# Reworking SyncE's order, copying the keys' rest earlier, and issuing three loads from ScalarE, in a cross-attention and mixture-of-experts kernel

## The chip, the cores and the metric

The program runs on one core of a Trainium2 chip (trn2). The metric is device time in microseconds (us), the median of a few runs. One further execution was recorded by the profiler, and every row below comes from that execution. TensorE is PE in the rows, VectorE is DVE, ScalarE is ACT, GpSimd is POOL, SyncE is SP; SPq and ACTq are DMA instructions that SyncE and ScalarE issue.

## The reference

```python
def xattn(encoder_feature, decoder_feature, Wq, Wk, Wv, ...):      # 128 batches of 128 x 256
    q = decoder_feature @ Wq.T; k = encoder_feature @ Wk.T; v = encoder_feature @ Wv.T
    # 32 half-heads of 8 dims for q and k, 16 heads of 16 dims for v
    att = softmax(einsum('bhtd,bhnd->bhtn', q, k) / sqrt(8))
    att = att[:, :, 0] - lam * att[:, :, 1]
    return einsum('bhtn,bhnd->bhtd', att, v)

x = x + xattn(ctx_1024, layernorm(x), Wq, Wk, Wv, ...)
h = layernorm(x)
# 16 experts, top 2 by sigmoid score, weights normalized and times 2.5, and one shared expert
x = x + sum over the chosen experts of w * (silu(h @ w_gate[e]) * (h @ w_up[e])) @ w_down[e]
      + (silu(h @ ws_gate) * (h @ ws_up)) @ ws_down
```

## The kernel before, in words

The first stage does attention, the norms, the shared expert and the routing. The second stage runs 288 tiles of 128 rows through their experts. The change is in the first stage alone.

The first stage has 64 steps of two batches each, software-pipelined: in step `it` the engines do the attention of step `it`, the maxima of the scores of step b = it+1, the queries' and keys' bf16 parts of step k2 = n2 = it+2, the projections of step a = it+3, the norm of step xs = it+4, and, behind, the residual, second norm and shared expert of d = it-1 and r = it-2. Steps 4 to 57 are a hardware loop of two steps per turn; the rest are written out. Within a step each engine runs through 16 groups, k = 0 to 15, and `side` (TensorE) or the list of `if k == ...` (ScalarE, VectorE) hangs the other work on a group. GpSimd has one list per step without groups. Each engine executes its list in the order written, and semaphores tie the lists together.

The lines that matter here:

- TensorE, `both`: in group k four score matmuls of this step (L487, into `st_ps`) and four of the next step's for the maxima (L494, into `mx_ps`). In group 3 also `route` (L583), which writes the bank `M0` and therefore waits until ScalarE has copied the values out of it (L839, semaphore `a_v`). In groups 3 and 5 `gate_up` (L576).
- ScalarE: group k begins with the exponential of the scores (L826, `prob<-st_ps`). Group 2 also has `copy_max` (L798), group 3 the copy of the values (L839, `v_sb<-ms_ps`), group 4 the bf16 copy of the keys' rest (L849, from `k_rest` to `kp[:, 1]`), group 5 the tanh of the shared expert, group 7 the norm of x, group 15 the keys' copies (L888, L889).
- GpSimd, once per step in this order: `key_rest` (L1308, keys minus their first bf16 part, into `k_rest`), two residual parts (L1322, L1329), `norm_terms` (L1283, L1285, L1288) of xs, `split` (L1313, the third bf16 part of the keys, which waits for L849), and further down `norm_terms` of d, which waits for VectorE's statistics (L1021), then indirect stores (L1350, L1344), residual parts and the queries' `split`. `key_rest` of the next step follows the last indirect store.
- VectorE: a maximum reduction per group (L982), and between these the shared expert (L1026, L1029), the choice of two experts, the residual's statistics (L1019, L1021).
- SyncE: an order of DMA issues written out by hand. `put_parts` (L355) writes the bf16 parts of queries or keys to `stack_dram`, six copies each; `load_stacks(s, u, h)` (L362) reads them back as stacked operands, two loads each; `put_max` (L370) writes the maxima's rows into the stack; L407 loads the context, L423 the x for the residual (`x_res`), L427 the x for the norm (`x_in`).

Of the kernel before, what the change touches and what calls it, by code (L numbers as in the profile page):

```python
# [25 lines left out]
PARTS = 3  # L26
COPIES = 6
# [40 lines left out]
def program(nc, x, ctxT, lq1, lk1, lq2, lk2, wqT, wkT, wvT, gate_wT, w_gu, w_dn, ws_gu, ws_dn, out):  # L68
# [31 lines left out]
    with ExitStack() as st:  # L100
# [237 lines left out]
        def _(sp):  # L338
# [43 lines left out]
                sp.dma_start(w_dn_sb[:, :, :], w_dn).then_inc(d_dn, 16)  # L382

            def step(it):
                b, n2, xs = it.plus(1), it.plus(2), it.plus(4)
                p = it.par()
                if it.k is None and it.off in (NS - 1, NS):
                    load_experts(it.off - NS + 1)
                    if it.off == NS:
                        load_down()  # L390
                if b.is_in(0, NS):
                    wait(sp, p_st, NCH, it)
                    wait(sp, p_mx, NCH, b)
                    load_stacks(b, 1, 1)
                    load_stacks(b, 1, 0)
                if n2.is_in(0, NS):
                    wait(sp, g_qs, 1, n2, 1)
                    put_parts(n2, 0, qp, d_qw, Q_COPIES, range(PARTS))
                if it.is_in(0, NS):
                    put_max(it, 1)  # L400
                if n2.is_in(0, NS):
                    put_parts(n2, 0, qp, d_qw, Q_COPIES, range(PARTS, COPIES))
                    wait(sp, g_ks, 1, n2, 1)
                    put_parts(n2, 1, kp, d_kw, K_COPIES, range(COPIES))
                if xs.is_in(1, NS):
                    wait(sp, g_cl, 1, xs)
                    sp.dma_start(c_in[:, :, :],  # L407
                                 ctxT[bass.ds(xs.idx(), 1)].rearrange("g p k t -> (g p) k t")).then_inc(d_c, 16)
                if n2.is_in(0, NS):
                    wait(sp, p_st, NCH, it, NCH // 2)  # L410
                    wait(sp, p_mx, NCH, b, NCH // 2)
                    wait(sp, d_qw, PW_Q, n2, PW_Q)
                    wait(sp, d_kw, PW_K, n2, PW_K)
                    if n2.k is None and n2.off < 2:
                        sp.wait_ge(g_ones, n2.off + 1)
                    load_stacks(n2, 0, 1)
                if b.is_in(0, NS):
                    put_max(b, 0)
                if n2.is_in(0, NS):
                    load_stacks(n2, 0, 0)  # L420
                if b.is_in(0, NS):
                    wait(sp, g_x2, 4, it, 0)
                    sp.dma_start(x_res[1 - p][:, :, :],  # L423
                                 x_g[bass.ds(b.idx(), 1)].rearrange("g p u d -> (g p) u d")).then_inc(d_res[1 - p], 16)
                if xs.plus(1).is_in(1, NS):
                    wait(sp, a_n1, 2, xs, 2)
                    sp.dma_start(x_in[:, :, :],  # L427
                                 x_g[bass.ds(xs.plus(1).idx(), 1)].rearrange("g p u d -> (g p) u d")).then_inc(d_x, 16)

            steps(sp, step)  # L430

# [353 lines left out]
        def _(act):  # L785
# [9 lines left out]
            def copy_max(s, u):  # L795
                wait(act, p_mT, 2, s, u + 1)
                wait(act, d_m[u], MR, s)
                nc.scalar.activation(mxT[u][:, :], TO.bitcast(BF16)[0:2 * SUB, 0:P], ACT.Copy).then_inc(a_mT, 1)  # L798
# [16 lines left out]
            def step(it):  # L815
                a, b, k2, d, xs, r = it.plus(3), it.plus(1), it.plus(2), it.plus(-1), it.plus(4), it.plus(-2)
                do_a, do_b, do_k, do_c, do_d, do_xs, do_r = (s.is_in(0, NS) for s in (a, b, k2, it, d, xs, r))
                for k in range(NCH):
# [14 lines left out]
                        copy_out(d, 3)  # L833
                    if k == 2 and do_c:
                        copy_max(it, 1)
                    if k == 3 and do_b:
                        wait(act, p_v, 1, b, 1)
                        wait(act, p_pv, NCH, it)
                        nc.scalar.activation(v_sb[b.par()][:, :].rearrange("p (u h d) -> p u h d", u=2,  # L839
                                                                              h=HEADS)[:, :, :, 0:DH],  # L840
                                             M0[:, :].rearrange("p (u h d) -> p u h d", u=2, h=HEADS),
                                             ACT.Copy).then_inc(a_v, 1)
                    if k == 4 and do_r:
                        wait(act, p_lg, 1, r, 1)
                        wait(act, v_rt, RT, r)
                        nc.scalar.activation(ez[:, :, 0], M0[:, 0:2 * E], ACT.Exp, scale=-1.0).then_inc(a_e, 1)
                    if k == 4 and do_k:
                        wait(act, g_kr, 1, k2, 1)
                        nc.scalar.activation(kp[:, 1, :], k_rest[:, :], ACT.Copy).then_inc(a_kb, 1)  # L849
                    if k == 5 and do_c:  # L850
                        copy_out(it, 0)
                    if k == 5 and do_r:
# [9 lines left out]
                    if k == 7 and do_xs:  # L862
                        wait(act, d_x, 16, xs, 16)
                        wait(act, p_xT, 1, xs)
                        norm(xs, x_in, mv1, nb1, xn, g_nb1, a_n1)
                    if k == 11 and do_b:
                        copy_max(b, 0)
                    if k == 11 and do_a:
# [357 lines left out]
        def _(gp):  # L1226
# [126 lines left out]
            def step(it):  # L1353
# [3 lines left out]
                    key_rest(k2)  # L1357
                if do_d:
                    residual(d, 2)
                if do_xs:  # L1360
                    norm_terms(xs, mv1, nb1, ve1, v_s1, g_ve1, g_r1, g_nb1)
                if do_k:
                    split(k2, k_rest, kp, a_kb, g_ks)
                if do_d:
                    residual(d, 3)
                if do_a:
# [102 lines left out]
```

## Time and profile before

| | |
|---|---|
| median of 3 runs | 2256.83 us (2256.3 to 2265.62) |
| the profiled execution | 2249.22 us |
| its span, first to last instruction | 2247.5 us |
| mean granted TensorE clock | 0.972 |
| first stage | about 0 to 1,700 us: 64 steps |
| one step in the middle | 25.35 us (route at 900.73 to route at 926.08 us) |

The profiled execution's own time is 1.7 us above its span. It is 7.6 us below the median of the runs.

### The profile page before, as it was taken

The numbers are of one execution on the slowest core, as the hardware profiler recorded it, in microseconds if no ns is written. First come the engines' busy times: TensorE is split into PE (matmuls) and PEld (weight loads), VectorE is DVE, ScalarE is ACT, GpSimd is POOL, SyncE is SP. The second block draws the span as 40 slices with busy tenths as digits, with TensorE's granted clock in tenths as the row PEclk, the third lists the DMA queues.
The fourth block names the chain that finished last, engine by engine and source line by source line (L and its number), as shares of the span: only waits on it lengthen the run. The fifth ranks groups of instructions, "written<-read, shape, count | busy, mean of one in ns | idle before, by whom it ended". The sixth has DMA issues, their size and how long they took to land.

```text
span 2247.5 us, 76469 instructions
## 1 busy us (share of the span) xinstructions
PE 2021.7 (90%) x20840; PEld 1405.2 (63%) x20840; DVE 1584.5 (71%) x4623; ACT 1426.2 (63%) x3511; POOL 1446.2 (64%) x2183
## 2 busy tenths in 40 slices
PE   4999999999999999999999999999977988889996
PEld 3666665566656566656656566666546877768775
DVE  3777777777777777778777777778765655546554
ACT  2777777777777777777776777777763444434443
POOL 4466777767677676767676767767664555545554
PEclk8899999999999999999999999999987999999999
DMA  5997777777777777777777777878846777667774
GB/s 133 222 225 192 187 195 190 178 189 184 191 190 184 186 194 185 185 183 182 191 193 178 184 188 190 194 181 216 228 173 180 223 214 214 199 178 220 220 223 127
DMA packets 616921, 432.05 MB, mean 192 GB/s; under 512 B 447811, under 2 KB 562634, under 8 KB 616400
## 3 DMA queue, kind: packets, MB, share of 16 engines
q1 hardware_dynamic: 556528, 319.91, 58.3%
q0 software_dynamic: 32256, 84.47, 11.8%
q10 hardware_dynamic: 28000, 26.03, 3.8%
q8 instruction: 64, 1.05, 0.2%
q14 instruction: 73, 0.60, 0.1%
HBM read 234.59 MB, written 197.72 MB: 192 GB/s over the span
## 4 chain that ended last, share of the span: by engine, by line
PE 67%; DVE 15%; issue 10%; ACT 3%; DMA 2%; SPq 1%; POOL 1%; DVEq 1%; another core or an unknown queue 1%; ACTq 0%; POOLq 0%
PE mx_ps L494 11%; PE o_ps L527 7%; DVE mx L982 6%; PE ms_ps L778 5%; PE o_ps L538 5%; PE ms_ps L555 5%; PE mx_ps L557 4%; PE mx_ps L555 4%; PE ms_ps L576 4%; PE st_ps L756 3%; PE mx_ps L556 3%; PE ms_ps L583 3%; PE st_ps L487 3%; PE ms_ps L556 3%; PE ms_ps L557 2%
## 5 line engine op out<-in xcount | busy, mean ns | idle before, releaser
L982 DVE TENSOR_REDUCE mx<-mx_ps 128x4 f32<-128x512 f32 x1024 | 686.3, 685 | 300.4 <-PE mx_ps L494 294.2
L826 ACT ACTIVATE prob<-st_ps 128x512 f32<-128x512 f32 x1024 | 604.5, 598 | 357.8 <-PE st_ps L487 353.5
L494 PE MATMUL mx_ps<-stacks 48*128 48x128 bf16 x4096 | 396.7, 221 | 67.6 <-DVE mx L982 33.8
L487 PE MATMUL st_ps<-stacks 50*128 50x128 bf16 x4096 | 394.9, 220 | 0.0
L494 PEld LDWEIGHTS mx_ps<-stacks 48*128 48x128 bf16 x4096 | 230.9, 95 | 228.6 <-issue 105.9
L527 PE MATMUL o_ps<-prob,v_sb 128*32 128x256 f32 x4096 | 331.6, 396 | 0.8 <-ACT prob L826 0.4
L1344 POOL DMA_INDIRECT rows_dram<-rowt,posi x256 | 253.7, 991 | 67.6 <-issue 64.3
L555 PE MATMUL ms_ps<-e_lo 128*128 128x256 f32 x768 | 264.7, 345 | 18.1 <-issue 11.1
L923 ACT ACTIVATE rows_T<-st_ps 128x256 fp32r<-128x256 f32 x288 | 111.7, 388 | 192.2 <-PE st_ps L756 137.3
L487 PEld LDWEIGHTS st_ps<-stacks 50*128 50x128 bf16 x4096 | 229.8, 95 | 2.5 <-issue 1.5
L1413 POOL DMA_INDIRECT sums_dram<-stacks x144 | 141.7, 984 | 130.4 <-DVE stacks L1220 70.2
L1417 POOL DMA_INDIRECT out<-stacks x144 | 141.7, 984 | 121.7 <-issue 62.6
L556 PE MATMUL ms_ps<-e_lo 128*128 128x256 f32 x768 | 219.7, 286 | 0.0
L557 PE MATMUL ms_ps<-e_lo 128*128 128x256 f32 x768 | 219.2, 285 | 0.0
L555 PE MATMUL mx_ps<-e_hi,rows_T 128*128 x576 | 192.3, 334 | 27.7 <-DVE prob L1213 25.6
L555 PEld LDWEIGHTS ms_ps<-e_lo 128*128 128x128 f32 x768 | 147.6, 192 | 97.2 <-issue 69.9
L1207 DVE TENSOR_TENSOR rows_lo<-st_ps,rows_T 128x256 fp32r<-128x256 f32 x288 | 121.1, 421 | 95.5 <-issue 51.1
L1220 DVE SCALAR_TENSOR_TENSOR stacks<-ms_ps,stacks 128x256 f32<-128x256 f32 x288 | 138.6, 481 | 67.2 <-PE ms_ps L778 49.0
L778 PE MATMUL ms_ps<-w_dn_sb,v_sb 128*128 x576 | 176.3, 388 | 1.0 <-DVE stacks L1220 0.4
L1350 POOL DMA_INDIRECT base_dram<-base_t,posi x128 | 139.1, 1087 | 53.1 <-issue 47.9
L538 PE MATMUL o_ps<-ident,oT 128*128 128x128 f32 x1024 | 169.6, 289 | 0.4 <-issue 0.4
L557 PE MATMUL mx_ps<-e_hi,rows_lo 128*128 x576 | 165.0, 286 | 0.0
(155 smaller groups left out, 4694.4 us busy)
## 6 DMA issues: line engine op xcount, KB each, us to landing
stack_dram<-w_dn_sb SPq DMA_DIRECT2D x768, 128.0 KB
stacks<-stack_dram SPq DMA_DIRECT2D x512, 192.0 KB
stacks<-rows_dram SPq DMA_DIRECT2D x288, 130.0 KB
w_dn_sb<-in_x SPq DMA_DIRECT2D x64, 256.0 KB
w_dn_sb<-in_ctxT SPq DMA_DIRECT2D x64, 256.0 KB
x_res<-in_x SPq DMA_DIRECT2D x64, 256.0 KB
stacks<-sums_dram SPq DMA_DIRECT2D x78, 128.0 KB
stacks<-base_dram SPq DMA_DIRECT2D x76, 128.0 KB
```

The lines of the kernel that those rows point to most:

```text
L487: return pe.matmul(st_ps[k % 2][:, i * P:(i + 1) * P], k_st[p][64 * h:64 * h + KROWS, u, j, :], q_st[p][64 * h:64 * h + KROWS, u, j, :], s ...
L494: return pe.matmul(mx_ps[k % 2][:, i * P:(i + 1) * P], q_st[p][64 * h:64 * h + ROWS, u, j, :], k_st[p][64 * h:64 * h + ROWS, u, j, :], sta ...
L527: mm = pe.matmul(OT[SLOT * g:SLOT * (g + 1), gg * SW:(gg + 1) * SW], v_sb[s.par()][:, (u * HEADS + 2 * c + i) * SLOT:(u * HEADS + 2 * c + ...
L538: mm = pe.transpose(out_ps, src, ident[:, :])
L555: pe.matmul(out_ps, rnd(still[0]), rnd(moving[0]), start=start, stop=False)
L556: pe.matmul(out_ps, rnd(still[0]), rnd(moving[1]), start=False, stop=False)
L557: return pe.matmul(out_ps, rnd(still[1]), rnd(moving[0]), start=False, stop=stop)
L778: pe.matmul(eo_ps[t.off % 2][:, 0:D], hid_T[t.off % 4][:, :], w_dn_sb[:, bass.ds(down, 1), :].rearrange("p e n -> p (e n)"), start=True, s ...
L826: nc.scalar.activation(prob[k % 4][:, :], st_ps[k % 2][:, :], ACT.Exp, scale=float(HALF) ** -0.5).then_inc(a_exp, 1)
L982: v.tensor_reduce(mx[:, u, c * CHUNK:(c + 1) * CHUNK], mx_ps[k % 2][:, :].rearrange("p (c n) -> p c n", c=CHUNK), AX.X, ALU.max).then_inc( ...
L1344: g.indirect_dma_start(rows_dram[k][:, :], bass.IndirectOffsetOnAxis(ap=posi[p][:, u, k:k + 1], axis=0), rowt[p][:, u, :], None).then_inc( ...
L1413: g.indirect_dma_start(sums_dram[:, :], bass.IndirectOffsetOnAxis(ap=row[:, C_NEXT:C_NEXT + 1], axis=0), sums, None, bounds_check=N_FIRST ...
```

## The change

SyncE's step now issues all six copies of the queries' parts at once, where three stood before and three behind `put_max(it, 1)`. Both pairs of `load_stacks(n2, 0, ...)` stand ahead of `put_max(b, 0)`, where one stood before it and one behind. The three loads of context, `x_res` and `x_in` leave SyncE and stand in ScalarE's list: `x_in` in group 8, `x_res` in group 10, the context in group 14 (the order of the `if`s in the text puts them behind group 7's norm; each runs in its own group). Each keeps its wait. ScalarE's copy of the keys' rest goes from group 4 to the end of group 2. GpSimd's `split` of the keys goes ahead of `norm_terms` of xs.

```diff
@@ SyncE
                 if n2.is_in(0, NS):
                     wait(sp, g_qs, 1, n2, 1)
-                    put_parts(n2, 0, qp, d_qw, Q_COPIES, range(PARTS))
+                    put_parts(n2, 0, qp, d_qw, Q_COPIES, range(COPIES))
                 if it.is_in(0, NS):
                     put_max(it, 1)
                 if n2.is_in(0, NS):
-                    put_parts(n2, 0, qp, d_qw, Q_COPIES, range(PARTS, COPIES))
                     wait(sp, g_ks, 1, n2, 1)
                     put_parts(n2, 1, kp, d_kw, K_COPIES, range(COPIES))
-                if xs.is_in(1, NS):
-                    wait(sp, g_cl, 1, xs)
-                    sp.dma_start(c_in[:, :, :], ...
...
                     load_stacks(n2, 0, 1)
+                    load_stacks(n2, 0, 0)
                 if b.is_in(0, NS):
                     put_max(b, 0)
-                if n2.is_in(0, NS):
-                    load_stacks(n2, 0, 0)
-                if b.is_in(0, NS):
-                    wait(sp, g_x2, 4, it, 0)
-                    sp.dma_start(x_res[1 - p][:, :, :], ...
-                if xs.plus(1).is_in(1, NS):
-                    wait(sp, a_n1, 2, xs, 2)
-                    sp.dma_start(x_in[:, :, :], ...
@@ ScalarE
                     if k == 2 and do_c:
                         copy_max(it, 1)
+                    if k == 2 and do_k:
+                        wait(act, g_kr, 1, k2, 1)
+                        nc.scalar.activation(kp[:, 1, :], k_rest[:, :], ACT.Copy).then_inc(a_kb, 1)
                     if k == 3 and do_b:
...
-                    if k == 4 and do_k:
-                        wait(act, g_kr, 1, k2, 1)
-                        nc.scalar.activation(kp[:, 1, :], k_rest[:, :], ACT.Copy).then_inc(a_kb, 1)
...
+                    if k == 8 and xs.plus(1).is_in(1, NS):
+                        wait(act, a_n1, 2, xs, 2)
+                        act.dma_start(x_in[:, :, :], ...).then_inc(d_x, 16)
+                    if k == 10 and do_b:
+                        wait(act, g_x2, 4, it, 0)
+                        act.dma_start(x_res[b.par()][:, :, :], ...).then_inc(d_res[b.par()], 16)
+                    if k == 14 and xs.is_in(1, NS):
+                        wait(act, g_cl, 1, xs)
+                        act.dma_start(c_in[:, :, :], ...).then_inc(d_c, 16)
@@ GpSimd
                 if do_d:
                     residual(d, 2)
+                if do_k:
+                    split(k2, k_rest, kp, a_kb, g_ks)
                 if do_xs:
                     norm_terms(xs, mv1, nb1, ve1, v_s1, g_ve1, g_r1, g_nb1)
-                if do_k:
-                    split(k2, k_rest, kp, a_kb, g_ks)
```

## Rows read from the trace of the kernel before

**Rows 1.** The page: busy time, share of the span and instructions of each engine.

```profile
PE 2021.7 (90%) x20840; PEld 1405.2 (63%) x20840; DVE 1584.5 (71%) x4623; ACT 1426.2 (63%) x3511; POOL 1446.2 (64%) x2183
```

**Rows 2.** Waits: who waited for whom; us in total, times, longest us.

```profile
POOL ve L1283 <- DVE mv L1021: 136.7, 62, 4.6
...
PEld ms_ps L583 <- ACT v_sb L839: 55.1, 57, 1.2
...
PE mx_ps L494 <- DMA stacks<-stack_dram: 6.3, 1, 6.3
...
PE mx_ps L494 <- DMA stacks<-mxT: 1.7, 3, 1.1
```

**Rows 3.** Timeline, TensorE: start us, us, instructions, idle before and its releaser.

```profile
900.73 1.07 PE L583 MATMUL ms_ps<-gw_sb,h2T 128*128 128x16 f32 x8 [0.77 <-ACT v_sb L839]
...
926.08 1.06 PE L583 MATMUL ms_ps<-gw_sb,h2T 128*128 128x16 f32 x8 [0.42 <-ACT v_sb L839]
...
951.34 1.06 PE L583 MATMUL ms_ps<-gw_sb,h2T 128*128 128x16 f32 x8 [0.76 <-ACT v_sb L839]
```

**Rows 4.** Timeline, ScalarE: groups 10, then 2 to 5, then 3.

```profile
910.18 0.60 ACT L826 ACTIVATE prob<-st_ps 128x512 f32<-128x512 f32 x1 [0.93 <-PE st_ps L487]
...
924.79 0.27 ACT L798 ACTIVATE mxT<-o_ps 64x128 bf16<-64x128 bf16 x1 [0.93 <-PE o_ps L543]
924.97 0.58 ACT L826 ACTIVATE prob<-st_ps 128x512 f32<-128x512 f32 x1
925.44 0.58 ACT L839 ACTIVATE v_sb<-ms_ps 128x512 f32<-128x512 f32 x1
...
928.11 0.63 ACT L849 ACTIVATE w_dn_sb<-k_rest 128x512 bf16<-128x512 f32 x1
...
950.20 0.60 ACT L826 ACTIVATE prob<-st_ps 128x512 f32<-128x512 f32 x1 [1.28 <-PE st_ps L487]
```

**Rows 5.** Timeline, GpSimd: two steps.

```profile
912.05 0.24 POOL L1283 TENSOR_SCALAR ve<-mv 128x2 f32<-128x2 f32 x1 [2.21 <-DVE mv L1021]
...
924.16 1.16 POOL L1308 TENSOR_TENSOR k_rest<-w_dn_sb 128x512 f32<-128x512 f32 x1
...
928.93 1.16 POOL L1313 TENSOR_TENSOR w_dn_sb<-k_rest,w_dn_sb 128x512 bf16<-128x512 f32 x1 [0.65 <-ACT w_dn_sb L849]
...
949.61 1.16 POOL L1308 TENSOR_TENSOR k_rest<-w_dn_sb 128x512 f32<-128x512 f32 x1
```

**Rows 6.** Timeline, VectorE, between the route and the statistics.

```profile
905.03 0.69 DVE L982 TENSOR_REDUCE mx<-mx_ps 128x4 f32<-128x512 f32 x1 [0.28 <-PE mx_ps L494]
...
911.60 0.18 DVE L1021 BATCH_NORM_AGGREGATE mv<-bs 128x2 f32<-128x6 f32 x1 [0.15 <-DVE bs L1019]
```

**Rows 7.** Timeline, all engines, a step of the start.

```profile
29.87 1.16 POOL L1308 TENSOR_TENSOR k_rest<-w_dn_sb 128x512 f32<-128x512 f32 x1 [1.10 <-ACT w_dn_sb L889]
...
31.06 0.63 ACT L849 ACTIVATE w_dn_sb<-k_rest 128x512 bf16<-128x512 f32 x1 [0.78 <-POOL k_rest L1308]
...
31.60 0.61 ACT L861 ACTIVATE e_lo<-w_dn_sb 128x512 fp32r<-128x512 f32 x1
```

**Rows 8.** Waits, SyncE's own.

```profile
SPq L284 <- ACT mxT L798: 144.6, 79, 3.1
SPq L284 <- POOL w_dn_sb L1313: 141.1, 56, 4.8
```

**Rows 9.** Single lines' DMA issues: ns min/median/max, first and last start us.

```profile
L355 SPq DMA_DIRECT2D stack_dram<-w_dn_sb x768: 3/522/4832, 28.8 to 1618.7; - x192
...
L427 SPq DMA_DIRECT2D w_dn_sb<-in_x x63: 379/385/586, 19.1 to 1553.0; - x63
...
L917 ACTq DMA_DIRECT2D stacks<-base_dram x68: 344/345/380, 1715.1 to 1958.9; - x68
```

**Rows 10.** Windows of two steps: length, busy time per engine, granted clock, DMA share.

```profile
466.80:492.20 25.40, 23.87 (x278) 15.33 (x276) 20.23 (x59) 18.64 (x43) 17.86 (x30) 1.00 0.75 189
492.20:519.10 26.90, 24.84 (x276) 15.95 (x276) 19.21 (x59) 18.49 (x42) 18.14 (x30) 0.94 0.72 177
```

More of the change, by code:

```diff
@@ L384, in step @@
             def step(it):
-                b, n2, xs = it.plus(1), it.plus(2), it.plus(4)
-                p = it.par()
+                b, n2 = it.plus(1), it.plus(2)
                 if it.k is None and it.off in (NS - 1, NS):
@@ L401, in step @@
                 if n2.is_in(0, NS):
-                    put_parts(n2, 0, qp, d_qw, Q_COPIES, range(PARTS, COPIES))
                     wait(sp, g_ks, 1, n2, 1)
                     put_parts(n2, 1, kp, d_kw, K_COPIES, range(COPIES))
-                if xs.is_in(1, NS):
-                    wait(sp, g_cl, 1, xs)
-                    sp.dma_start(c_in[:, :, :],
-                                 ctxT[bass.ds(xs.idx(), 1)].rearrange("g p k t -> (g p) k t")).then_inc(d_c, 16)
                 if n2.is_in(0, NS):
@@ L416, in step @@
                     load_stacks(n2, 0, 1)
+                    load_stacks(n2, 0, 0)
                 if b.is_in(0, NS):
                     put_max(b, 0)
-                if n2.is_in(0, NS):
-                    load_stacks(n2, 0, 0)
-                if b.is_in(0, NS):
-                    wait(sp, g_x2, 4, it, 0)
-                    sp.dma_start(x_res[1 - p][:, :, :],
-                                 x_g[bass.ds(b.idx(), 1)].rearrange("g p u d -> (g p) u d")).then_inc(d_res[1 - p], 16)
-                if xs.plus(1).is_in(1, NS):
-                    wait(sp, a_n1, 2, xs, 2)
-                    sp.dma_start(x_in[:, :, :],
-                                 x_g[bass.ds(xs.plus(1).idx(), 1)].rearrange("g p u d -> (g p) u d")).then_inc(d_x, 16)
             steps(sp, step)
@@ L865, in step @@
                         norm(xs, x_in, mv1, nb1, xn, g_nb1, a_n1)
+                    if k == 8 and xs.plus(1).is_in(1, NS):
+                        wait(act, a_n1, 2, xs, 2)
+                        act.dma_start(x_in[:, :, :],
+                                      x_g[bass.ds(xs.plus(1).idx(), 1)].rearrange("g p u d -> (g p) u d")).then_inc(d_x, 16)
+                    if k == 10 and do_b:
+                        wait(act, g_x2, 4, it, 0)
+                        act.dma_start(x_res[b.par()][:, :, :],
+                                      x_g[bass.ds(b.idx(), 1)].rearrange("g p u d -> (g p) u d")).then_inc(d_res[b.par()], 16)
+                    if k == 14 and xs.is_in(1, NS):
+                        wait(act, g_cl, 1, xs)
+                        act.dma_start(c_in[:, :, :],
+                                      ctxT[bass.ds(xs.idx(), 1)].rearrange("g p k t -> (g p) k t")).then_inc(d_c, 16)
                     if k == 11 and do_b:
```

## The prediction

> **What bounds the kernel now.** I read the busy line first, then the waits, then two steps of the timeline on each engine. The busy line shows TensorE at 90% and the other three near 63 to 71% [rows 1]: TensorE is the engine to fill, so an edit pays only where it shortens what TensorE waits for. The waits name that. TensorE waits 57 times for ScalarE's copy of the values before it may route (L839), once in almost every step, 55.1 us in all [rows 2]. It waits for loads of stacks only 6.3 + 1.7 = 8.0 us in the whole run [rows 2]. The timeline gives the length of a step, from route to route: 926.08 - 900.73 = 25.35 us, then 951.34 - 926.08 = 25.26 us [rows 3].
>
> What lies just ahead of the route matters most here. In group 3 of ScalarE the exponential starts at 924.97, the copy of the values at 925.44, and the route at 926.08 [rows 4, 3]: 0.47 and then 0.64 us between starts. GpSimd meanwhile runs `key_rest` from 924.16 for 1.16 us, to 925.32, and in the next step from 949.61 to 950.77 [rows 5]. So the keys' rest is ready only after ScalarE has begun exponential 3 (924.97 and 950.20 [rows 4]). The copy of it (L849) stands at 928.11 in group 4, nearly 3 us later, where nothing holds it up.
>
> **The copy of the keys' rest.** This edit carries the forecast. ScalarE executes in order; behind the copy in its new place stand exponential 3, the values' copy, and TensorE's route. All of these now wait for `key_rest`. A step of the start shows the pattern already: `key_rest` starts at 29.87, ends at 31.03, the copy starts at 31.06 after 0.78 us idle, and ScalarE's next instruction starts at 31.60 [rows 7]. That is 0.03 us to the copy and 0.54 from the copy to what follows. The route then comes 0.03 + 0.54 + 0.47 + 0.64 = 1.68 us after the end of `key_rest`: at 925.32 + 1.68 = 927.00 in place of 926.08, 0.92 us late, and in the next step at 950.77 + 1.68 = 952.45 in place of 951.34, 1.11 us late.
>
> Does that repeat in every step, or only once? It repeats if `key_rest` hangs on the route of the step before. It does: the route at 900.73 is followed by the shared expert's matmuls and by VectorE, which waits for TensorE still at 905.03 and ends its statistics at 911.60 + 0.18 = 911.78 [rows 6]; GpSimd has then been idle for 2.21 us for these statistics and begins its norm terms at 912.05 [rows 5]. From there GpSimd works through its list (norm terms, indirect stores, residual) to the end of `key_rest` at 925.32. So from route to end of `key_rest` it is 925.32 - 900.73 = 24.59 us, and in the next step 950.77 - 926.08 = 24.69. The wait for the statistics is no accident of this step: 62 times, 136.7 us, 2.2 us each [rows 2]. With the copy ahead of the route the ring is closed: route, VectorE's statistics, GpSimd's list, `key_rest`, copy, exponential 3, values' copy, route. Its length is 24.59 + 1.68 = 26.27 and 24.69 + 1.68 = 26.37 us against 25.35 and 25.26 now: +0.92 and +1.11, mean +1.02 us a step. A late route shifts everything in the ring alike, so no slack absorbs it. TensorE's wait is recorded 57 times, and some 61 of the 64 steps have all parts of the ring (I leave out the first and the last): 61 x 1.02 = 62 us.
>
> Bounds of this term. Below: exponential 3 needs the scores anyway, TensorE falls behind by the same amount, and the values' copy may follow exponential 3 with less distance; without the 0.54 us in which the copy occupies ScalarE the step would grow by 0.48 us, 29 us in all. Above: GpSimd's times vary from step to step (its wait for the statistics is 2.2 us in the mean and 4.6 at most [rows 2]); such lateness is hidden now by the copy's late place and then not. A step in five late by 4.6 - 2.2 = 2.4 us would be 12 x 2.4 = 29 us more: 91 us. I take 62, because rows 5 and rows 7 give each of its parts in this very pattern.
>
> **GpSimd's `split` ahead of the norm terms.** It waits 0.65 us for the copy now [rows 5]; with the early copy it won't. But behind it GpSimd waits 2.21 us for VectorE anyway, so the 0.65 us goes into that wait: nothing gained. If the norm of x came to wait for these norm terms, it would be by one `split`, 1.16 us a step; the norm stands four groups later, some 6 us, so I take nothing.
>
> **The copy's leaving group 4** frees 0.63 us of ScalarE there [rows 4]. ScalarE is idle before other exponentials (0.93 and 1.28 us for TensorE [rows 4]): nothing.
>
> **SyncE's order.** SyncE waits 144.6 us for the maxima's copies and 141.1 for the keys' `split` [rows 8], 1.8 and 2.5 us each time: it is not short of time there. Three more part copies ahead of `put_max(it, 1)` cost 3 x 0.522 = 1.57 us of issue [rows 9], which fits into the 1.83 us that it waits there on average (144.6/79). The queries' parts go out earlier and stacks sooner; TensorE has waited 8.0 us for stacks in the whole run [rows 2], so 8 us is the most that this can bring. One `load_stacks` more ahead of `put_max(b, 0)` is two issues, near 1 us at the same price; if the maxima's row then came late by as much in every step, that would be 64 us; TensorE's waits for that row come to 1.7 us in the whole run [rows 2], so I take nothing for both.
>
> **The loads on ScalarE.** SyncE is freed of three issues of which one has a price, 0.385 us; ScalarE pays three, and its own issues elsewhere cost 0.345 us [rows 9], so about 1.04 us a step. Group 10 begins with 0.93 us idle [rows 4], and ScalarE (the fourth column, behind TensorE, its weight loads and VectorE) is busy 18.64 us of a step's 25.40 [rows 10]. The cover is the idle time before its exponentials. If all of it were gone, 61 x 1.04 = 63 us, on other groups than the route's. The bound from the other side is that SyncE's time, 3 x 0.385 = 1.16 us a step, is returned in full: 71 us. I take nothing, as SyncE waits 286 us in these two rows alone [rows 8].
> The Trainium skill, "DMA: Bandwidth & Descriptors", section "Issuing engines are not separate DMA queues", says that DMAs started by different engines run on the same 16 DMA engines and that starting them from several saves the sequencer's time alone. By it these three moves do nothing beyond 0.39 us of sequencer each; rows 8 agree so far that such time is not what SyncE lacks.
>
> **The sum.** The profiled execution took 2249.22 us; 2249.22 + 62 = 2311. The median of the runs shown is 7.6 us above that execution, so the forecast of the median is 2311 + 8 = 2319 us.
>
> **Rivals.** *More low clock.* The granted clock, 1.00 for 2.4 GHz, fell in some steps towards its lower level, 1.2 GHz: the window from 492.20 has 0.94 in the mean and takes 26.90 us, where the one before has 1.00 and 25.40 [rows 10], 1.5 us for one fall. The route's wait grows from some 0.7 to 1.7 us; if a longer stop let the clock fall in 15 more steps, one in four, that is 15 x 1.5 = 22 us on top: 2341. For it: the wait that grows is TensorE's most regular one. Against: the falls shown are rare (the mean clock of the page is 0.972), though that wait stands in nearly every step.
> The Trainium skill, "TensorE: Matmul & The Clock Gate", Part 1, says that activity releases the throttle and idleness brings it back; the rows show the two levels, and no row tells whether 1 us more of idle is enough.
>
> *No change.* The route's delay is taken up elsewhere: `key_rest` ends 0.9 us or more sooner once `split` and SyncE's order no longer hold anything, so that the copy is ready by the end of group 2 (it must end by 924.97 - 0.54 - 0.03 = 924.40, so 0.92 us sooner). That gives 2257. Against: the 2.21 us that GpSimd waits in the middle [rows 5] swallow whatever it gains ahead of it.
>
> *Faster.* One mechanism: SyncE's 1.16 us, given back in each step, bring stacks and maxima sooner, TensorE's first groups start sooner, and with them the statistics and `key_rest`, by more than the 0.92 to 1.11 us from which it decides. Half of 1.16 us in 61 steps is 35 us: 2222. For it: SyncE is the one engine that serves all stacks. Against: the 8 us that TensorE waits for its loads.
>
> **How the numbers follow.** The ring as forecast has 0.73, with a range of its own by the bounds of its term: 2249 + 29 + 8 = 2286 to 2249 + 91 + 8 = 2348; more low clock 0.15; no change 0.08; faster 0.04. The range given is 2286 to 2352: the ring's own, and a little above it for the low clock together with a few late steps. It leaves out the 0.12 of no change and faster. A change of 0.5%, 11 us, is about what a measurement of this kernel tells from none. The chance of slower is 0.73 + 0.15 = 0.88, of the same 0.08, of faster 0.04.
>
> **What would show it.** In the profile after: the copy of the keys' rest starts 0.03 us after the end of `key_rest`, with idle time before it, and a new row of waits, ScalarE for GpSimd's `k_rest`, some 60 times. Exponential 3 and the values' copy follow without a pause. Route to route 26.3 us. TensorE's wait for the values' copy some 1 us longer each time. GpSimd's wait for the statistics still there, and longer by what `split` no longer waits; SyncE's wait for `split` shorter. Wrong would be the forecast if `key_rest` ended before group 2 on ScalarE, if GpSimd no longer waited for the statistics, or if steps grew with the copy's wait at nothing; then SyncE's or ScalarE's new issues are to be looked at.

## The result and the profile after

The changed kernel takes 2415.56 us (median, 2403.91 to 2418.75) against 2258.78 us for the kernel before in the same comparison: 1.0689 times as long, 95% interval 1.0644 to 1.0734. The forecast was 2319 us. The direction was right and the loss was two and a half times as large: 157 us where 62 had been worked out.

The profiled execution took 2403.91 us, its span is 2402.2, 154.7 us more than before, and the mean granted clock is 0.930 against 0.972. The page of the changed kernel, first its busy line, then the chain that ended last (shares of the span by engine; "issue" is time in which an engine waited for nothing that the profile shows):

```profile
PE 2110.0 (88%) x20840; PEld 1450.2 (60%) x20840; DVE 1587.2 (66%) x4623; ACT 1450.5 (60%) x3511; POOL 1443.2 (60%) x2183
...
PE 37%; issue 22%; POOL 18%; DVE 13%; ACT 4%; DMA 2%; SPq 2%; POOLq 1%; another core or an unknown queue 1%; DVEq 1%; ACTq 0%
```

The same chain of the kernel before:

```profile
PE 67%; DVE 15%; issue 10%; ACT 3%; DMA 2%; SPq 1%; POOL 1%; DVEq 1%; another core or an unknown queue 1%; ACTq 0%; POOLq 0%
```

GpSimd has gone from 1% of the chain to 18%: the end of the program now hangs on it. TensorE executes the same 20,840 matmuls and is busy 88 us longer [rows 1], which is what a lower clock looks like. The waits of the changed kernel (us in total, times, longest) answer to [rows 2]:

```profile
POOL ve L1280 <- DVE mv L1018: 142.3, 64, 4.6
...
PEld ms_ps L568 <- ACT v_sb L827: 127.5, 61, 5.3
...
ACT w_dn_sb L823 <- POOL k_rest L1305: 71.8, 59, 3.9
```

The new row is the third: ScalarE's copy of the keys' rest waits for GpSimd in 59 steps. TensorE's wait for the values' copy has risen from 55.1 to 127.5 us, and GpSimd's wait for the statistics is still there. One step in the timeline (start us, us, instructions, idle before and its releaser), GpSimd, then ScalarE, then TensorE, with the same matmuls of the kernel before in the fence behind:

```profile
921.04 1.16 POOL L1305 TENSOR_TENSOR k_rest<-w_dn_sb 128x512 f32<-128x512 f32 x1
...
922.23 0.63 ACT L823 ACTIVATE w_dn_sb<-k_rest 128x512 bf16<-128x512 f32 x1 [1.91 <-POOL k_rest L1305]
922.77 0.58 ACT L811 ACTIVATE prob<-st_ps 128x512 f32<-128x512 f32 x1
923.24 0.59 ACT L827 ACTIVATE v_sb<-ms_ps 128x512 f32<-128x512 f32 x1
...
923.88 1.07 PE L568 MATMUL ms_ps<-gw_sb,h2T 128*128 128x16 f32 x8 [1.90 <-ACT v_sb L827]
...
925.21 1.01 PE L523 MATMUL o_ps<-ident,oT 128*128 128x128 f32 x4
...
926.70 1.08 PE L512 MATMUL o_ps<-prob,v_sb 128*32 128x256 f32 x8
927.70 1.64 PE L561 MATMUL ms_ps<-h2T,ws_gu_sb 128*128 128x256 f32 x4
```

```profile
927.41 0.66 PE L538 MATMUL o_ps<-ident,oT 128*128 128x128 f32 x4
...
928.32 0.64 PE L527 MATMUL o_ps<-prob,v_sb 128*32 128x256 f32 x8
928.89 1.13 PE L576 MATMUL ms_ps<-h2T,ws_gu_sb 128*128 128x256 f32 x4
```

Read the first fence downwards: `key_rest` ends at 922.20, the copy starts 0.03 later, exponential 3 0.54 after that, the values' copy 0.47, the route 0.64: 1.68 us, digit for digit as forecast. Then read TensorE's last three lines against the second fence. The same work takes 1.01 in place of 0.66, 1.08 in place of 0.64, 1.64 in place of 1.13 us: just behind the stop of 1.90 us TensorE runs slowly, from 925.21 to 929.34. Four consecutive steps of the changed kernel, from route to route (length; busy time of TensorE, its weight loads, VectorE, ScalarE, GpSimd; granted clock, DMA share, GB/s):

```profile
895.98:923.88 27.90, 25.05 (x276) 15.89 (x276) 19.74 (x58) 18.92 (x41) 17.89 (x30) 0.94 0.73 170
923.88:951.70 27.82, 25.09 (x277) 16.07 (x277) 19.80 (x58) 18.87 (x41) 17.95 (x30) 0.94 0.75 171
951.70:980.55 28.85, 26.46 (x277) 16.75 (x277) 19.74 (x58) 18.91 (x41) 17.89 (x30) 0.88 0.70 166
980.55:1006.85 26.30, 23.56 (x277) 15.32 (x277) 19.74 (x58) 18.87 (x41) 17.94 (x30) 1.00 0.76 181
```

The last of the four has the clock at 1.00 and takes 26.30 us: the forecast's 26.3. The others have 0.94 or 0.88 and take 1.5 to 2.5 us more, with VectorE, ScalarE and GpSimd busy as long as ever.

To see how much each part weighs I cut the ring into three in 55 steps of each trace (the third to the 57th): from the route to the end of VectorE's statistics, from there to the end of `key_rest`, from there to the next route. "Stop" is TensorE's idle time ahead of the route. A step counts as slowed when the first stretch is over 11.8 us; undisturbed it is mostly 11.05 to 11.14.

```
mean us              step   stop  route-stat.  stat.-rest  rest-route  slowed
before              25.45   0.58     11.27       13.67        0.52      6 of 55
after               28.10   1.78     12.75       13.67        1.69     46 of 55
```

The step grew by 2.65 us: 1.17 between `key_rest` and the route (the ring as forecast), nothing in GpSimd's list, and 1.48 between route and statistics (the clock). The trace's own record of the granted clock agrees: it goes to the lower level in 6 of these steps before and in 46 after. Times 55 the two parts are 64 us and 81 us, 146 of the 154.7 us; the rest lies in the steps at both ends.

### The profile page after: what moved, and what is told of

The parts are those of the page before. It is cut to its first block, busy times and chain, and to the rows that moved or that the text cites. A ratio compares the mean times of both kernels' runs of the same rounds, so it can differ in the third digit from the quotient of the medians.

```text
span 2402.2 us, 75913 instructions
## 1 busy us (share of the span) xinstructions
PE 2110.0 (88%) x20840; PEld 1450.2 (60%) x20840; DVE 1587.2 (66%) x4623; ACT 1450.5 (60%) x3511; POOL 1443.2 (60%) x2183
## 3 DMA queue, kind: packets, MB, share of 16 engines
q10 hardware_dynamic: 71616, 75.85, 11.8%
## 4 chain that ended last, share of the span: by engine, by line
PE 37%; issue 22%; POOL 18%; DVE 13%; ACT 4%; DMA 2%; SPq 2%; POOLq 1%; another core or an unknown queue 1%; DVEq 1%; ACTq 0%
POOL rows_dram L1341 6%; PE ms_ps L561 5%; PE ms_ps L763 5%; PE mx_ps L542 4%; PE mx_ps L479 4%; PE mx_ps L540 4%; DVE mx L979 3%; PE ms_ps L568 3%; PE st_ps L741 3%; POOL k_rest L1305 3%; PE o_ps L512 3%; PE mx_ps L541 3%; PE o_ps L523 2%; POOL att L1319 2%; POOL mv L1282 2%
## 5 line engine op out<-in xcount | busy, mean ns | idle before, releaser
L479 PE MATMUL mx_ps<-stacks 48*128 48x128 bf16 x4096 | 417.4, 229 | 57.7 <-DVE mx L979 20.4
L472 PE MATMUL st_ps<-stacks 50*128 50x128 bf16 x4096 | 415.2, 228 | 0.8 <-ACT prob L811 0.8
L479 PEld LDWEIGHTS mx_ps<-stacks 48*128 48x128 bf16 x4096 | 244.9, 99 | 233.5 <-issue 121.7
L512 PE MATMUL o_ps<-prob,v_sb 128*32 128x256 f32 x4096 | 351.7, 417 | 0.7 <-ACT prob L811 0.4
L472 PEld LDWEIGHTS st_ps<-stacks 50*128 50x128 bf16 x4096 | 243.5, 98 | 3.4 <-ACT prob L811 1.7
L1319 POOL TENSOR_TENSOR att<-o_sc 128x128 f32<-128x128 f32 x256 | 118.0, 461 | 144.6 <-DVE o_sc L1000 143.1
L561 PE MATMUL ms_ps<-h2T,ws_gu_sb 128*128 128x256 f32 x512 | 187.9, 502 | 0.0
L523 PE MATMUL o_ps<-ident,oT 128*128 128x128 f32 x1024 | 180.0, 302 | 0.5 <-issue 0.4
```

What stands on the lines that cost most here:

```text
L472: return pe.matmul(st_ps[k % 2][:, i * P:(i + 1) * P], k_st[p][64 * h:64 * h + KROWS, u, j, :], q_st[p][64 * h:64 * h + KROWS, u, j, :], s ...
L479: return pe.matmul(mx_ps[k % 2][:, i * P:(i + 1) * P], q_st[p][64 * h:64 * h + ROWS, u, j, :], k_st[p][64 * h:64 * h + ROWS, u, j, :], sta ...
L512: mm = pe.matmul(OT[SLOT * g:SLOT * (g + 1), gg * SW:(gg + 1) * SW], v_sb[s.par()][:, (u * HEADS + 2 * c + i) * SLOT:(u * HEADS + 2 * c + ...
L523: mm = pe.transpose(out_ps, src, ident[:, :])
L561: mm = pe.matmul(M1[:, k * SW:(k + 1) * SW], ws_gu_sb[:, h, k * HID:(k + 1) * HID], h2T[:, h, :], start=(h == 0), stop=(h == DK - 1))
```

## The experiments

The theory after the result: the copy ahead of exponential 3 closes the ring (some 60 us), and the longer stop of TensorE that comes with it makes the clock fall in most steps (some 90 us); the other parts cost nothing. The rivals: SyncE's order or ScalarE's DMA issues carry what the ring doesn't; or the stretch behind the route is longer for another reason than the clock. Ratios are against the kernel before on the same chip.

**The copy alone.** The kernel before with ScalarE's copy moved and `split` ahead of the norm terms.

```diff
                     if k == 2 and do_c:
                         copy_max(it, 1)
+                    if k == 2 and do_k:
+                        wait(act, g_kr, 1, k2, 1)
+                        nc.scalar.activation(kp[:, 1, :], k_rest[:, :], ACT.Copy).then_inc(a_kb, 1)
...
-                    if k == 4 and do_k:
-                        wait(act, g_kr, 1, k2, 1)
-                        nc.scalar.activation(kp[:, 1, :], k_rest[:, :], ACT.Copy).then_inc(a_kb, 1)
...
+                if do_k:
+                    split(k2, k_rest, kp, a_kb, g_ks)
                 if do_xs:
                     norm_terms(xs, mv1, nb1, ve1, v_s1, g_ve1, g_r1, g_nb1)
-                if do_k:
-                    split(k2, k_rest, kp, a_kb, g_ks)
```

> The kernel before with only two parts of the change: the copy of the keys' rest at the end of group 2, and split ahead of the norm terms. SyncE's order and the three loads stay as before. Theory (the copy closes the ring over GpSimd, and the longer stop ahead of the route lets TensorE's clock fall in most steps): everything of the change is in these two edits, 2415 us like the full change, 2400 to 2430; route 1.69 us after the end of key_rest, step mean 28.1 us, from route to the end of the statistics 12.6 us in most steps against 11.1 before. Rival (the ring gives only the forecast 62 us, and what came beyond it belongs to SyncE's order or to ScalarE's new DMA issues): 2310 to 2340 us, steps near 26.4 us.

Measured: 2403.81 us, 1.0630 (1.0580 to 1.0680). Steps 28.18 us, route 1.69 us behind `key_rest`, 49 of 55 steps slowed. The two edits carry the loss; the interval overlaps that of the full change, so nothing is shown to be left for the rest of it.

**SyncE's order and the loads, without the copy.** The full change with copy and `split` back at their old places.

```diff
-                    if k == 2 and do_k:
-                        wait(act, g_kr, 1, k2, 1)
-                        nc.scalar.activation(kp[:, 1, :], k_rest[:, :], ACT.Copy).then_inc(a_kb, 1)
...
+                    if k == 4 and do_k:
+                        wait(act, g_kr, 1, k2, 1)
+                        nc.scalar.activation(kp[:, 1, :], k_rest[:, :], ACT.Copy).then_inc(a_kb, 1)
...
+                if do_xs:
+                    norm_terms(xs, mv1, nb1, ve1, v_s1, g_ve1, g_r1, g_nb1)
                 if do_k:
                     split(k2, k_rest, kp, a_kb, g_ks)
-                if do_xs:
-                    norm_terms(xs, mv1, nb1, ve1, v_s1, g_ve1, g_r1, g_nb1)
```

> The full change with the copy of the keys' rest back in group 4 and split back behind the norm terms: what is left is SyncE's order and the three loads on ScalarE's queue. Theory: nothing, 2259 us within 0.5% (2248 to 2270), steps of 25.35 us. Rival (these parts cost what the ring doesn't explain, 2415 - 2311 - 8 = some 95 us): 2350 us, and the clock falls here too. A third possibility, a gain from SyncE's freed time: below 2248 us.

Measured: 2294.70 us, 1.0147 (1.0099 to 1.0196). A miss between theory and rival: 37 us that I had put at nothing, and mostly not by the clock: it falls in 11 of 55 steps against 6, three of the 11 being the long steps that follow. In the profiled execution the first route comes at 128.66 us against 113.96 before, and three of the later steps take 31.53, 29.40 and 30.96 us; each follows a step in which GpSimd is some 2 us late. In the first of these steps TensorE stands idle 3.59 us for a row of the maxima (DMA issues of SyncE; then TensorE):

```profile
653.66 1.72 SPq L362 DMA_DIRECT2D stacks<-stack_dram  x4
655.56 1.30 SPq L370 DMA_DIRECT2D stacks<-mxT  x2
...
661.75 0.26 PE L479 MATMUL mx_ps<-stacks 48*128 48x128 bf16 x1 [3.59 <-DMA stacks<-mxT]
```

The row (`put_max`, L370) is issued at 655.56, behind both pairs of `load_stacks` (L362), where one pair stood ahead of it before.

**The two halves of that.** SyncE's order alone, with the loads where they were, and the loads alone, with SyncE's order otherwise as before.

```diff
-                    put_parts(n2, 0, qp, d_qw, Q_COPIES, range(PARTS))
+                    put_parts(n2, 0, qp, d_qw, Q_COPIES, range(COPIES))
...
-                    put_parts(n2, 0, qp, d_qw, Q_COPIES, range(PARTS, COPIES))
...
                     load_stacks(n2, 0, 1)
+                    load_stacks(n2, 0, 0)
                 if b.is_in(0, NS):
                     put_max(b, 0)
-                if n2.is_in(0, NS):
-                    load_stacks(n2, 0, 0)
```

That is the order; the loads alone are the three `dma_start` of the change, taken from SyncE and added on ScalarE.

```diff
-                if xs.plus(1).is_in(1, NS):
-                    wait(sp, a_n1, 2, xs, 2)
-                    sp.dma_start(x_in[:, :, :], ...
...
+                    if k == 8 and xs.plus(1).is_in(1, NS):
+                        wait(act, a_n1, 2, xs, 2)
+                        act.dma_start(x_in[:, :, :], ...
```

> The kernel before with SyncE's new order alone (all six copies of the queries' parts ahead of the second row of maxima, both stack loads ahead of the first row); the three loads stay on SyncE at their places. Theory (order_and_loads was 37 us slower; there TensorE waited for the maxima's row after each late step of GpSimd, because SyncE issues that row now behind its waits): all of it is the order, 2285 to 2305 us. Rival (the loads on ScalarE, which then collide with SyncE's transfers): 2258 us within 0.5%.

> The kernel before with the three loads alone moved to ScalarE's queue. Theory (they cost ScalarE time in which it waits anyway, and SyncE's freed time isn't lacking): 2258 us within 0.5%. Rival (they are what costs in order_and_loads): 2285 to 2305 us.

Measured: 2267.04 us, 1.0033 (1.0004 to 1.0061) for the order, 2269.60 us, 1.0053 (1.0031 to 1.0075) for the loads. Neither the theory (all in the order) nor the rival: each costs 8 to 10 us, and together they cost 37. TensorE's waits for a row of the maxima came to 1.7 us in the whole run before [rows 2]; here they are, first with the order alone, then with the loads alone, then with both:

```profile
PE mx_ps L492 <- DMA stacks<-mxT: 5.4, 5, 2.1
...
PE mx_ps L482 <- DMA stacks<-mxT: 10.4, 4, 3.6
...
PE mx_ps L479 <- DMA stacks<-mxT: 26.0, 9, 4.1
```

The rise of these waits is about half of the first loss and most of the other two. With the loads alone the row is issued at its old place, so the order of the issues can't be all that makes it late. Alone, either edit shows its waits mainly in the first steps (first route at 119.6 and 124.1 us against 114.0 before), but the full change, which has both edits, has its first route at 113.0 us and waits 2.6 us for such rows. What makes the two cost more together isn't settled.

**The copy behind the values.** The full change, the copy of the keys' rest one place later than the copy that TensorE waits for.

```diff
                         copy_max(it, 1)
-                    if k == 2 and do_k:
-                        wait(act, g_kr, 1, k2, 1)
-                        nc.scalar.activation(kp[:, 1, :], k_rest[:, :], ACT.Copy).then_inc(a_kb, 1)
                     if k == 3 and do_b:
...
                                              ACT.Copy).then_inc(a_v, 1)
+                    if k == 3 and do_k:
+                        wait(act, g_kr, 1, k2, 1)
+                        nc.scalar.activation(kp[:, 1, :], k_rest[:, :], ACT.Copy).then_inc(a_kb, 1)
```

> The full change, but ScalarE's copy of the keys' rest stands in group 3 behind the copy of the values: still earlier than before, no longer ahead of exponential 3, the values' copy and the route. Theory (only what stands behind the copy matters): the ring is open, 2259 us within 0.7% (2243 to 2275); the copy starts near 0.5 us after the values' copy and waits little or nothing. Rival (an earlier copy, and the earlier split and key parts that follow from it, cost by themselves): 2290 us or more.

Measured: 2261.08 us, 1.0025 (0.9992 to 1.0059). The ring is open, rest to route 0.51 us, 9 steps slowed. The copy (L830) follows the values' copy (L824) at once:

```profile
935.54 0.58 ACT L824 ACTIVATE v_sb<-ms_ps 128x512 f32<-128x512 f32 x1
936.02 0.62 ACT L830 ACTIVATE w_dn_sb<-k_rest 128x512 bf16<-128x512 f32 x1
```

Its place in ScalarE's list, ahead of exponential 3 and the values' copy or behind them, is worth 154 us. And with the copy this early, hence `split` and the key parts too, SyncE's order and the loads cost nothing that can be told from no change: their 37 us appear only with the copy and `split` at their old places.

**Work in the stop.** The full change, TensorE computes half of the shared expert's first product twice in group 3.

```diff
+                    if k == 3:
+                        gate_up(0)
                     mm = gate_up(k // 2 - 1)
```

> The full change, and TensorE computes the gate half of the shared expert twice in group 3 (same result written twice): 1.1 us of additional matmuls that lie in the 1.4 to 1.9 us in which it otherwise stands idle ahead of the route. The ring stays: the route can't start before the values' copy. Theory (about 60 us of the loss are the ring, and about 90 us are low clock after the stop): the stop shrinks to 0.3 to 0.8 us, the clock stays at 1.00 in most steps, from route to statistics is 11.1 us again, steps 26.5 us, in all 2315 to 2345 us in spite of more work on TensorE. Rival (the 1.5 us more from route to statistics come from VectorE's or ScalarE's order, not from the clock): 2415 us or slower, and the granted clock near 0.93 as in the full change or the 12.6 us still there.

Measured: 2357.99 us, 1.0428 (1.0378 to 1.0478): 58 us faster than the full change with more work on TensorE, and outside of what was expected. The windows and the routes that begin them tell why (window rows as above; routes with the stop ahead):

```profile
899.91 0.51 PE L568 MATMUL ms_ps<-gw_sb,h2T 128*128 128x16 f32 x3 [1.03 <-ACT v_sb L829]
927.36 0.40 PE L568 MATMUL ms_ps<-gw_sb,h2T 128*128 128x16 f32 x2 [0.48 <-ACT v_sb L829]
```

```profile
899.91:927.36 27.45, 25.93 (x280) 16.94 (x280) 19.72 (x58) 18.85 (x41) 17.91 (x30) 0.94 0.74 173
927.36:953.75 26.39, 24.40 (x281) 16.07 (x281) 19.75 (x58) 18.86 (x41) 17.94 (x30) 1.00 0.77 180
```

The ring is unchanged (1.69 us), the stop was shortened by 0.85 us, not 1.1, to 0.5 and 1.0 us by turns, and the clock still falls in 24 of 55 steps, 22 of them behind a stop of 1.0 and the other two behind longer ones. Where the stop is 0.5 us the step takes 26.4 us, the ring's own length. That the time goes down when TensorE does more rules out that VectorE's or ScalarE's order makes the stretch long.

**A stop without GpSimd.** The kernel before with one, then two further activations ahead of exponential 3.

```diff
+        spare = [sb(f"spare{i}", [P, 512]) for i in range(2)]      # range(1) in the first
...
+                        for tile in spare if k == 3 else []:
+                            nc.scalar.activation(tile[:, :], st_ps[k % 2][:, :], ACT.Exp,
+                                                 scale=float(HALF) ** -0.5)
                         nc.scalar.activation(prob[k % 4][:, :], st_ps[k % 2][:, :], ACT.Exp,
```

> The kernel before, nothing of the change, with one additional activation on ScalarE directly ahead of exponential 3 (the same exponential into a spare tile that nobody reads; about 0.48 us). It makes TensorE stand idle about 0.5 us longer ahead of the route, without any wait for GpSimd. Theory (the length of TensorE's stop ahead of the route sets how often the clock falls, and whatever delays the values' copy is added to the step): steps longer by 0.48 us, 61 x 0.48 = 29 us, and some falls more, as the stop is then 0.8 to 1.3 us, between that of before (0.3 to 0.8) and that of the full change (1.4 to 1.9): 2287 us without falls more, up to 2340 with one in half of the steps. Rival (the low clock belongs to something else in the change): 2287 us and 6 falls as before.

> As exp3_plus1 with two such activations, about 1.0 us: TensorE's stop ahead of the route is then 1.3 to 1.8 us, about as long as in the full change. Theory: steps longer by 1.0 us, 58 us in all, and a fall of the clock in most steps, some 50 x 1.5 to 2 = 75 to 100 us: 2390 to 2415 us, granted clock near 0.93, 12.6 us from route to statistics. Rival (the low clock needs something else of the change, the copy's wait for GpSimd or the other edits): 2316 us with few falls.

Measured: 2328.97 us, 1.0325 (1.0266 to 1.0383), and 2374.71 us, 1.0520 (1.0468 to 1.0573). The first lies in the theory's range, though the clock falls more often than in the half of the steps that its upper end took; the second lies 15 us below what the theory gave, and 59 us above the rival (its profiled execution, 2390.6 us, is the slowest of its runs). Nothing of the change is in these kernels and ScalarE waits for `k_rest` only once, as before, yet 41 and 46 of 55 steps are slowed. What they share with the full change is the stop:

```
kernel               stop   slowed      step
values_first        -0.13    2 of 55    24.41
rest_early_alone    -0.03    1 of 55    24.62
before               0.58    6 of 55    25.45
fill_pe              0.93   24 of 55    27.14
exp3_plus1           1.09   41 of 55    26.83
exp3_plus2           1.58   46 of 55    27.72
after                1.78   46 of 55    28.10
```

(Means in us. A stop below 0 is the modelled end of a matmul past the start of the next. The first two kernels follow.) A mean hides what a single step does, so here are the same 55 steps of all fourteen kernels, each step sorted by its own stop, with the number in which the record of the granted clock goes to the lower level:

```
stop                 falls
up to 0.6 us         5 of 390
0.6 to 0.9          39 of 134
0.9 to 1.2          42 of 55
1.2 and more       164 of 191
```

**The rest earlier.** The full change with `key_rest` ahead of GpSimd's last two indirect stores, and the kernel before with this one edit alone.

```diff
-                if do_k:
-                    key_rest(k2)
...
                 if do_c:
                     residual(it, 1)
+                if do_a:
+                    key_rest(a)
                 if do_r:
                     if not last:
                         scatter(r, 1, 0)
```

> The full change, with GpSimd's key_rest moved ahead of its last two indirect stores, into the end of the step before: it ends some 2.3 us sooner, so that the copy of the keys' rest at the end of group 2 finds it ready. Theory: the ring over GpSimd is open, and what the copy still costs is its own 0.54 us on ScalarE ahead of exponential 3, as one additional activation does: within 15 us of exp3_plus1, 2290 to 2340 us, and no idle time of ScalarE for k_rest. Rival (the place of the copy costs nothing once its wait is gone): 2259 us.

> The kernel before with one edit: GpSimd's key_rest ahead of its last two indirect stores, as in rest_early; ScalarE's copy stays in group 4, split, SyncE's order and the loads as before. rest_early was 54 us faster than before, where some loss was expected, and this asks which edit gave that. Theory (GpSimd's two indirect stores run at the start of a step, at the same time as results of TensorE come 1.3 to 2.5 us late; with key_rest between, they come later): nearly all of the gain is here, 2200 to 2220 us, and the copy of the maxima in group 2 no longer waits 0.9 us for TensorE. Rival (the early copy, or SyncE's order together with it, gives the gain): 2250 to 2262 us.

Measured: 2204.33 us, 0.9779 (0.9729 to 0.9829), and 2209.80 us, 0.9787 (0.9750 to 0.9825). The first was a miss, 86 us below the theory's lower end and 55 below the rival: opened in this way, the ring leaves no price of the copy, and the kernel is faster than before. The second tells that the copy has no part in that: the order of GpSimd does it. In the kernel with the one edit (ScalarE; then GpSimd):

```profile
923.88 0.62 ACT L826 ACTIVATE prob<-st_ps 128x512 f32<-128x512 f32 x1
924.36 0.28 ACT L798 ACTIVATE mxT<-o_ps 64x128 bf16<-64x128 bf16 x1
924.73 0.60 ACT L826 ACTIVATE prob<-st_ps 128x512 f32<-128x512 f32 x1
925.22 0.59 ACT L839 ACTIVATE v_sb<-ms_ps 128x512 f32<-128x512 f32 x1
```

```profile
922.77 1.17 POOL L1308 TENSOR_TENSOR k_rest<-w_dn_sb 128x512 f32<-128x512 f32 x1
924.08 0.99 POOL L1344 DMA_INDIRECT rows_dram<-rowt,posi  x1
925.38 0.97 POOL L1344 DMA_INDIRECT rows_dram<-rowt,posi  x1 [0.30 <-issue]
```

Before, the copy of the maxima had stood 0.93 us idle for TensorE's `o_ps` [rows 4]; here it follows exponential 2 at once, so all behind it, the values' copy too, comes sooner and the route's stop is gone. That is one half of it. In the 55 steps before, this copy waits in 26, and in 26 others exponential 3 waits 1.3 us for TensorE's scores instead (950.20 in [rows 4]); the stop behind these is 0.79 us, behind the others 0.41, and all 6 falls of the clock lie behind the longer ones. With the edit the copy waits in 2 steps and exponential 3 in 10. The two indirect stores lie later in the step than before. That they held up TensorE's signals fits these two waits, but exponential 0 starts as long behind its matmuls as before (1.42 against 1.48 us in the median), and no run changes the stores alone: it stays open.

**The values first.** The kernel before, ScalarE's copy of the values ahead of exponential 3.

```diff
+                    if k == 3 and do_b:
+                        wait(act, p_v, 1, b, 1)
+                        wait(act, p_pv, NCH, it)
+                        nc.scalar.activation(v_sb[b.par()][:, :]...,
+                                             ACT.Copy).then_inc(a_v, 1)
                     if do_c:
                         wait(act, p_st, NCH, it, k + 1)
...
-                    if k == 3 and do_b:
-                        wait(act, p_v, 1, b, 1)
...
```

> The kernel before, with ScalarE's copy of the values ahead of exponential 3 in place of behind it. Theory (TensorE's stop ahead of the route is on the path of every step): the route can start up to 0.47 us sooner, the stop goes from a mean of 0.58 to about 0.1 us, 57 x 0.45 = 25 us less: 2232 us, and no fall of the clock any more, 6 x 1.5 = 9 us: 2223 to 2235 us. Rival (exponential 3 is needed as much as the values' copy, or TensorE is held elsewhere): 2250 to 2265 us.

> The full change with key_rest early and, on ScalarE, the copy of the values ahead of exponential 3, so both edits that were faster alone (54 and 66 us). Theory (both take away the same stop of TensorE ahead of the route, which is 0.0 us in most steps of either): they don't add, 2180 to 2205 us. Rival (they take away different waits): 2130 to 2160 us.

Measured: 2191.75 us, 0.9706 (0.9646 to 0.9767), and, with the full change and the early rest, 2202.75 us, 0.9768 (0.9732 to 0.9803). The first beats both kernels, by more than its theory said: steps 24.41 us, 1.04 us shorter, though the stop ahead of the route was only 0.58 us in the mean. By the three stretches, the route comes 0.85 us sooner after the end of `key_rest` (0.33 us ahead of it in place of 0.52 behind), of which the stop is 0.58 + 0.13 = 0.71, and the stretch behind the route gives 11.27 - 11.05 = 0.22; my estimate had set the first at 0.45. ScalarE, then TensorE, in one step:

```profile
915.60 0.28 ACT L798 ACTIVATE mxT<-o_ps 64x128 bf16<-64x128 bf16 x1
915.76 0.60 ACT L826 ACTIVATE v_sb<-ms_ps 128x512 f32<-128x512 f32 x1
917.19 0.60 ACT L833 ACTIVATE prob<-st_ps 128x512 f32<-128x512 f32 x1 [0.83 <-PE st_ps L487]
...
917.37 0.96 PE L583 MATMUL ms_ps<-gw_sb,h2T 128*128 128x16 f32 x8
```

The values' copy no longer stands behind exponential 3, which still waits for scores (0.81 us in 35 of 55 steps): the swap takes out that wait as well as the 0.47 us that I had counted, and the route follows with no idle time ahead of it. The second is as its theory had it: both edits take away the same stop and don't add.

## Why the prediction was right and wrong

**The ring** was right in mechanism and size. `key_rest` ends after exponential 3 could begin; the copy, placed ahead of it, waits in 59 steps; the route comes 1.69 us behind `key_rest` in nearly every step; GpSimd's list from the statistics to `key_rest` takes 13.67 us as before. Forecast 1.02 us a step, measured 1.17 in the mean: the difference comes from three steps in which GpSimd is some 2 us late, which had been hidden (0.99 without them). `copy_after_values` opens the ring and takes the whole loss away.

**The step that failed** is the rival of the low clock, and with it the sum. The mechanism stood there (a longer stop ahead of the route lets the clock fall), but I priced it at 15 falls of 1.5 us, 22 us, gave it 0.15, and left it out of the likeliest case. It is 46 falls in 55 steps, 12.75 - 11.27 = 1.48 us in the mean over all steps, 81 us. The error was to read the 6 falls before as rare accidents: the stop was some 0.8 us in about half of the 55 steps, and all 6 falls lie there; the runs show that at 0.5 us there are next to none and at 1.0 us one in most steps. The forecast itself made the stop 1.0 us longer, so it had moved every step past the place where falls become common. In these 55 steps the trace of before has no stop over 0.85 us, so it could warn of this and not give the number. My upper bound, 91 us, held late steps of GpSimd in place of the clock.
The Trainium skill, "TensorE: Matmul & The Clock Gate", "HAM oscillation — how this bites in real kernels", describes a matmul kernel in which a wait for DMA in every turn of a loop makes the clock fall in every turn; the trace agrees, with 46 of 55 steps. The Trainium skill's waits there are some 3 to 5 us long; here stops of 1.0 to 1.9 us were followed by the falls, and the measurement decides.

**`split` ahead of the norm terms** at nothing: consistent with `copy_alone` and `copy_after_values`, though it was not run by itself.

**SyncE's order and the loads** at nothing was right in the full change (nothing shown beyond `copy_alone`), and wrong by themselves: 8, 10 and together 37 us. The price that I had weighed and put at nothing, a row of the maxima that comes late, is the one that came: TensorE waits 26.0 us for such rows with both edits and the copy at its old place, against 1.7 before. The cover I named, SyncE's waits, was real in a normal step; with both edits it failed in the steps behind a late GpSimd, and by its waits (9.1 us up to 135 us with the loads alone) also at the start. Why the rows come late with the loads alone isn't shown.
The Trainium skill, "DMA: Bandwidth & Descriptors", "Issuing engines are not separate DMA queues", would have the loads' move save the sequencer's time alone; the run shows no saving, but 10 us of loss.

**Faster** and **no change** did not occur: TensorE's waits for DMA remained small, and GpSimd's wait for the statistics stayed (142.3 us). It did not grow by what `split` no longer waits, as I had said it would: GpSimd now waits ahead of it, for VectorE's `o_sc` 114.1 us in place of 15.9 between 120 and 1,600 us.

## What to carry to other kernels

Before a wait is placed ahead of other work on an in-order engine, compare the time at which its data is ready with the time at which the work behind it starts, and follow what the work behind feeds: if the chain leads back to the same data one turn later, the difference is paid in every turn. Price a stop of TensorE twice, as its length and as the clock behind it, and take the second from the steps of the trace sorted by the length of their stop, not from their average. And where a stop stands in every step, try first the order of the two instructions ahead of it: here one swap was worth 3%.

## What the runs showed of the hardware

- TensorE's stops of 1.0 to 1.9 us, once in a step of 26 to 28 us, were followed by slow matmuls in most steps: 1.64 us for four that take 1.13, at a granted clock of 0.94 or 0.88 over the step. Behind stops of up to 0.6 us the clock fell in 5 of 390 steps.
- Additional matmuls in such a stop made the kernel 58 us faster.
- At the start of a step, exponential 0 starts 1.4 to 1.5 us (median) after the ends that the trace shows for its score matmuls, and waits for TensorE in at least 52 of 55 steps: 1.48 us before, 1.39 after, 1.42 with `key_rest` earlier. Two groups later the wait can be moved: with `key_rest` ahead of two indirect stores of GpSimd, which then come 2 us later in the step, ScalarE's copy of the maxima waited for TensorE in 2 of 55 steps in place of 26, and the time fell by 2.1%. What holds the results back isn't shown.
